# Attention with per-domain queries: the value products put on all four quarters of TensorE, with a new order on ScalarE and VectorE

### What is the reference?

```python
F, E, H, D = 50, 64, 2, 8          # positions, features, heads, domains
idx = domain_ids - 1
keys   = einsum('bfe,eo->bfo', inputs, W_key)
values = einsum('bfe,eo->bfo', inputs, W_Value)
querys = einsum('bfe,beo->bfo', inputs, W_Query_domains[idx])
# two heads of 32
scores = einsum('bihd,bjhd->bhij', q, k) / sqrt(32)
attn = softmax(scores, axis=-1)
out = einsum('bhij,bjhd->bihd', attn, v).reshape(b, f, e)
out = relu(out + einsum('bfe,eo->bfo', inputs, W_Res))
mean, var = mean(out, -1), mean(square(out - mean), -1)
out = (out - mean) * rsqrt(var + 1e-6) * ln_scale[idx][:, None, :] + ln_bias[idx][:, None, :]
```

### Which lines change?

The value products of a chunk go to all four quarters: pairs 0 to 2 use the upper rows, pairs 3 and 4 the lower rows, and the two samples of a pair the two halves of the columns. The value weights lie on both halves of the partitions, in both head orders. The results lie in the two banks of `t`, beside its halves; so the eviction of `t` waits for the value products that follow it as well (`v_mm`). The bank that this frees, and the one of `xt`, hold a lump of five input transposes: two lumps in place of three, and the second is turned after the values of step 3 and evicted at the end of that step. On ScalarE the exponential stands ahead of the evictions of the values. On VectorE the layer-norm jobs `scaled` (u = 0 and 4) and `squares` (u = 1) stand ahead of the softmax sum.

```diff
-XT_LUMPS = [(0, 4), (4, 3), (7, 3)]
+XT_LUMPS = [(0, 5), (5, 5)]
+V_PAIRS = [(0, 1, 2), (3, 4)]
+V0, T1 = 512 - 3 * E, 512 + 2 * E
...
+        ps_tv = ps_t2[:, :, :].rearrange("p a c -> p (a c)")
+        ps_xt = ps_t2[:, 2:4, :]
+        ps_v = ps_tv[:, V0:T1].rearrange("p (q e) -> p q e", e=E)
...
+                    if u == 0 and "out" in on:
+                        scaled(t - 13, 1)
+                    if u == 1 and "ln" in on:
+                        squares(k, 0)
+                    if u == 4 and "ln" in on:
+                        scaled(k, 0)
                     if lagged(on, u, 2):
...
-                    if u == 0 and "out" in on:
-                        scaled(t - 13, 1)
-                    if u == 1 and "ln" in on:
-                        squares(k, 0)
-                    if u == 4 and "ln" in on:
-                        scaled(k, 0)
...
                         act.wait_ge(S["t_mm"], c + 1)
+                        ge(act, S["v_mm"], c)
...
-                    if "xt" in on and u == 3:
-                        x_out(t, 1, on)
                     if lagged(on, u, 1):
                         c, b = chunk(t, u, 1), (u - 1) % U
+                        act.wait_ge(S["sub_done"], c + 1)
+                        nc.scalar.activation(e_sb[0:TOK, b, :, 0:F], e_sb[0:TOK, b, :, 0:F], ACT.Exp
+                                             ).then_inc(S["e_exp"], 1)
                         act.wait_ge(S["v_mm"], c + 1)
...
-                        act.wait_ge(S["sub_done"], c + 1)
-                        nc.scalar.activation(e_sb[0:TOK, b, :, 0:F], e_sb[0:TOK, b, :, 0:F], ACT.Exp
-                                             ).then_inc(S["e_exp"], 1)
+                    if "xt" in on and u == 3:
+                        x_out(t, 1, on)
...
-                        for q in range(PC):
-                            for s in range(2):
-                                k = slice(s * E, (s + 1) * E)
-                                last = nc.tensor.matmul(ps_v[s * E:s * E + F, q * E:(q + 1) * E],
-                                                        xbd[k, b, q, s, :], wv[k, :], start=True, stop=True)
+                        for i in range(3):
+                            for r in range(2):
+                                for e in range(2):
+                                    if i < len(V_PAIRS[r]):
+                                        q, k = V_PAIRS[r][i], slice(r * E, (r + 1) * E)
+                                        xs = xbd[k, b, q, e, :] if r == e else xsw[k, b, q, :]
+                                        last = nc.tensor.matmul(ps_v[e * E:e * E + F, q, :], xs, wv[k, e, :],
+                                                                start=True, stop=True)
                         last.then_inc(S["v_mm"], 1)
+                    if "xt" in on and u == 3:
+                        x_turn(t, 1)
```

More of the change, by code:

```diff
@@ L124, in sem @@
             return ctx.enter_context(nc.semaphore(name))
-        ps_s, ps_pt, ps_v, ps_y, ps_bk, ps_xt = (
+        ps_s, ps_pt, ps_y, ps_bk = (
             ctx.enter_context(nc.psum_tensor(n, [P, 512], F32))
-            for n in ("ps_s", "ps_pt", "ps_v", "ps_y", "ps_bk", "ps_xt"))
-        ps_t2 = ctx.enter_context(nc.psum_tensor("ps_t2", [P, 2, 512], F32))
+            for n in ("ps_s", "ps_pt", "ps_y", "ps_bk"))
+        ps_t2 = ctx.enter_context(nc.psum_tensor("ps_t2", [P, 4, 512], F32))
         ps_t = ps_t2[:, 0, :]
-        a_banks = [(ps_t2[:, 1, :], ps_xt), (ps_y, ps_bk)]
+        ps_tv = ps_t2[:, :, :].rearrange("p a c -> p (a c)")
+        ps_xt = ps_t2[:, 2:4, :]
+        ps_v = ps_tv[:, V0:T1].rearrange("p (q e) -> p q e", e=E)
+        a_banks = [(ps_xt[:, 0, :], ps_xt[:, 1, :]), (ps_y, ps_bk)]
         ident = sb("ident", [P, P])
         perm_id = sb("perm_id", [P, P])
-        wv = sb("wv", [P, E])
+        wv = sb("wv", [P, 2, E])
         a_tab = sb("a_tab", [P, D, H, E])
@@ L260, in _ @@
                     c0 = r * E + s * HD
-                    sp.dma_start(wv[s * E:(s + 1) * E, r * HD:(r + 1) * HD],
-                                 w_v[:, h * HD:(h + 1) * HD]).then_inc(S["wvr_in"], 16)
+                    for k in range(2):
+                        sp.dma_start(wv[k * E:(k + 1) * E, s, r * HD:(r + 1) * HD],
+                                     w_v[:, h * HD:(h + 1) * HD]).then_inc(S["wvr_in"], 16)
                     sp.dma_start(wres[s * E:(s + 1) * E, c0:c0 + HD],
@@ L303, in body @@
                     if "front" in on and u == 1:
-                        sp.wait_ge(S["xt_ev"], t // ITS * (ITS * 3))
+                        sp.wait_ge(S["xt_ev"], t // ITS * (ITS * 2))
                         sp.sem_inc(S["sp_go"], 1)
@@ L639, in _ @@
             act.wait_ge(S["act_c"], 2 + D)
-            act.wait_ge(S["wvr_in"], 8 * 16)
+            act.wait_ge(S["wvr_in"], 12 * 16)
             act.sem_inc(S["setup_act"], 1)
@@ L647, in x_out @@
                 f0, nf = XT_LUMPS[g]
-                act.wait_ge(S["xt_mm"], t * 3 + g + 1)
+                act.wait_ge(S["xt_mm"], t * 2 + g + 1)
                 if "lag" in on and g == 0:
@@ L654, in x_out @@
                         act.wait_ge(xb_in[b], (t - 5) * 64)
+                xv = ps_xt[:, :, :].rearrange("p a (f q) -> p q (a f)", f=4)
                 nc.scalar.activation(
                     xt[:, bass.ds(t // ITS % 2 * NP, NP), bass.ds(t % ITS * FI + f0, nf)],
-                    ps_xt[:, 0:nf * NP].rearrange("p (f q) -> p q f", f=nf), ACT.Copy).then_inc(S["xt_ev"], 1)
+                    xv[:, 0:NP, 0:nf], ACT.Copy).then_inc(S["xt_ev"], 1)
             def square(k, s):
@@ L690, in body @@
                         act.wait_ge(S["x_in"], (t + 1) * 32)
-                        ge(act, S["xt_mm"], t * 3)
+                        ge(act, S["xt_mm"], t * 2)
                         nc.scalar.activation(
@@ L705, in body @@
                         x_out(t, 0, on)
-                    if "xt" in on and u == 4:
-                        x_out(t, 2, on)
                     if "front" in on:
@@ L710, in body @@
                         act.wait_ge(S["t_mm"], c + 1)
+                        ge(act, S["v_mm"], c)
                         ge(act, S["s_mm"], c - AGO3[u] + 1)
                         nc.scalar.activation(t_sb[:, b, :, :, :],
-                                             ps_t2[:, :, 0:HW_].rearrange("p r (q i) -> p q r i", q=PC),
+                                             ps_tv[:, 0:2 * T1].rearrange("p (r c) -> p r c", r=2)[:, :, 0:HW_].rearrange(
+                                                 "p r (q i) -> p q r i", q=PC),
                                              ACT.Copy).then_inc(S["t_ev"], 1)
-                    if "xt" in on and u == 3:
-                        x_out(t, 1, on)
                     if lagged(on, u, 1):
                         c, b = chunk(t, u, 1), (u - 1) % U
+                        act.wait_ge(S["sub_done"], c + 1)
+                        nc.scalar.activation(e_sb[0:TOK, b, :, 0:F], e_sb[0:TOK, b, :, 0:F], ACT.Exp
+                                             ).then_inc(S["e_exp"], 1)
                         act.wait_ge(S["v_mm"], c + 1)
@@ L723, in body @@
                             last = nc.scalar.activation(
-                                vbd[r, b, :, :, s, :],
-                                ps_v[r, 0:PC * E].rearrange("p (q h d) -> p q h d", q=PC, h=H), ACT.Copy)
+                                vbd[r, b, :, :, s, :], ps_v[r, :, :].rearrange("p q (h d) -> p q h d", h=H), ACT.Copy)
                         last.then_inc(S["v_ev"], 1)
-                        act.wait_ge(S["sub_done"], c + 1)
-                        nc.scalar.activation(e_sb[0:TOK, b, :, 0:F], e_sb[0:TOK, b, :, 0:F], ACT.Exp
-                                             ).then_inc(S["e_exp"], 1)
+                    if "xt" in on and u == 3:
+                        x_out(t, 1, on)
             over(act, {"first": (0, 1), "xt": XT, "front": FRONT, "seventh": (6, 7),
@@ L773, in x_turn @@
                 f0, nf = XT_LUMPS[g]
-                ge(pe, S["xt_ev"], t * 3 + g)
+                ge(pe, S["xt_ev"], t * 2 + g)
                 for f in range(nf):
-                    last = nc.tensor.transpose(ps_xt[:, f * NP:(f + 1) * NP],
+                    last = nc.tensor.transpose(ps_xt[:, f // 4, f % 4 * P:f % 4 * P + NP],
                                                xint[0:NP, f0 + f, :, :].rearrange("p s e -> p (s e)"),
@@ L823, in body @@
                         last.then_inc(S["s_mm"], 1)
-                    if "xt" in on and u == 3:
-                        x_turn(t, 1)
                     if "front" in on:
@@ L830, in body @@
                             xs = xbd[k, u, :, e, :] if r == e else xsw[k, u, :, :]
-                            last = nc.tensor.matmul(ps_t2[e * E:(e + 1) * E, r, 0:HW_], a_sb[k, u, r ^ e, :], xs,
+                            last = nc.tensor.matmul(ps_tv[e * E:(e + 1) * E, r * T1:r * T1 + HW_], a_sb[k, u, r ^ e, :], xs,
```

(4 more changed lines are left out.)

### Where does the old version spend its time?

How to read it: one execution, slowest core, us unless ns; L and a number is a source line. 1 busy time by engine, 2 the same in 40 slices (tenths; PEclk the granted TensorE clock), 3 DMA queues, 4 the chain that set the end, 5 groups by cost and what they waited for, 6 DMA issues and landing times.

```text
span 8057.1 us, 332122 instructions
## 1 busy us (share of the span) xinstructions
PE 7541.8 (94%) x114183; PEld 6336.5 (79%) x114183; DVE 6243.0 (77%) x10883; ACT 6194.4 (77%) x12559; POOL 5754.3 (71%) x6421
## 2 busy tenths in 40 slices
PE   5999999999999999999999999999999999999995
PEld 4888788788888888888888888888888888888884
DVE  5677777777777777777777777777777777777776
ACT  2787777777777777777777777777777777777774
POOL 1477777777777777777777777777777777777777
PEclk8999999999999999999999999999999999999997
DMA  2455555555555555555555555555555555555553
GB/s 49 123 152 150 147 148 151 149 148 153 148 151 150 149 147 149 154 147 148 151 152 147 152 148 151 146 153 148 150 151 149 148 150 150 151 145 154 150 139 97
DMA packets 2028855, 1166.77 MB, mean 145 GB/s; under 512 B 1607056, under 2 KB 1945112, under 8 KB 2028819
## 3 DMA queue, kind: packets, MB, share of 16 engines
q1 hardware_dynamic: 1921107, 742.45, 36.7%
q0 software_dynamic: 107712, 423.86, 16.6%
HBM read 220.91 MB, written 216.28 MB: 54 GB/s over the span
## 4 chain that ended last, share of the span: by engine, by line
POOL 43%; issue 40%; DVE 8%; PE 5%; POOLq 2%; DMA 1%; ACT 1%; SPq 0%; DVEq 0%; ACTq 0%
POOL n_sb L380 12%; POOL o_sb L384 12%; DVE n_sb L579 6%; POOL e_sb L397 5%; POOL out_y L409 5%; POOL xin L368 4%; POOL nw L442 1%; PE ps_s L819 1%; POOL rstd L449 1%; POOL nw L444 1%; PE ps_y L800 1%; POOL gb_sb L429 1%; PE ps_t L831 1%; POOL x_idx L361 1%; PE ps_v L840 1%
## 5 line engine op out<-in xcount | busy, mean ns | idle before, releaser
L397 POOL TENSOR_TENSOR e_sb<-e_sb,sm 100x500 f32<-100x500 f32 x1650 | 1906.1, 1155 | 1409.5 <-DVE sm L593 1393.2
L819 PE MATMUL ps_s<-xbd,t_sb 128*100 128x100 f32 x16500 | 1856.9, 260 | 185.4 <-DMA xsw<-xt 131.0
L819 PEld LDWEIGHTS ps_s<-xbd,t_sb 128*100 128x100 f32 x16500 | 1586.9, 168 | 291.6 <-issue 216.4
L712 ACT ACTIVATE t_sb<-ps_t 128x500 f32<-128x500 f32 x1650 | 964.3, 584 | 897.5 <-PE ps_t L831 897.5
L605 DVE TENSOR_REDUCE mx<-ps_s 100x10 f32<-100x500 f32 x1650 | 1110.6, 673 | 494.5 <-PE ps_s L819 473.2
L723 ACT ACTIVATE vbd<-ps_v 50x320 f32<-50x320 f32 x3300 | 1418.4, 430 | 38.7 <-PE ps_v L840 19.2
L590 DVE TENSOR_REDUCE sm<-e_sb 100x10 f32<-100x500 f32 x1650 | 1104.9, 670 | 391.0 <-ACT e_sb L728 351.2
L840 PEld LDWEIGHTS ps_v<-wv,xbd 64*50 64x50 f32 x33000 | 1183.1, 124 | 241.1 <-issue 12.4
L800 PE MATMUL ps_y<-pt_sb,vbd 114*64 114x50 f32 x33000 | 1306.5, 226 | 0.0
L800 PEld LDWEIGHTS ps_y<-pt_sb,vbd 114*64 114x64 f32 x33000 | 1097.7, 138 | 211.8 <-issue 3.7
L728 ACT ACTIVATE e_sb<-e_sb 100x500 f32<-100x500 f32 x1650 | 1027.4, 623 | 262.8 <-DVE e_sb L610 228.9
(11 more groups left out here) (109 smaller groups left out, 9956.1 us busy)
## 6 DMA issues: line engine op xcount, KB each, us to landing
yst<-yt SPq DMA_DIRECT2D x330, 625.0 KB
xbd<-xt SPq DMA_DIRECT2D x1320, 125.0 KB
xsw<-xt SPq DMA_DIRECT2D x1320, 125.0 KB
a_sb<-a_tab SPq DMA_DIRECT2D x1650, 64.0 KB, 3.7
xbd<-xt SPq DMA_DIRECT2D x660, 62.5 KB
xsw<-xt SPq DMA_DIRECT2D x660, 62.5 KB
xin<-in_x,x_idx POOLq DMA_INDIRECT x660, 4.0
out_y<-o_sb,o_idx POOLq DMA_INDIRECT x660
```

Source lines behind the costliest of these rows:

```text
L397: nc.gpsimd.tensor_tensor(v, v, r, ALU.mult).then_inc(S["e_norm"], 1)
L819: last = nc.tensor.matmul(ps_s[0:TOK, q * TOK:(q + 1) * TOK], t_sb[:, BUF3[b], q, :, :].rearrange("p r i -> p (r i)"), xbd[:, b, q, :, :]. ...
```

### How fast was the old version?

| What | Before |
|---|---|
| median of three runs | 8062.55 us |
| profiled execution's own time / its span | 8058.88 us / 8057.1 us |
| TensorE matmul (PE) busy | 7541.8 us (94%) |
| VectorE (DVE) busy | 6243.0 us (77%) |
| ScalarE (ACT) busy | 6194.4 us (77%) |
| GpSimd (POOL) busy | 5754.3 us (71%) |
| `t_sb` eviction, ACT L712, mean of one | 584 ns, 1650 times |
| `vbd` eviction of values, ACT L723, mean of one | 430 ns, 3300 times |
| exponential, ACT L728, mean of one | 623 ns, 1650 times |
| maxima, DVE L605, mean of one | 673 ns, 1650 times |
| subtraction, DVE L610, mean of one | 679 ns, 1650 times |

### What was predicted before the run?

The prediction took TensorE to bound the kernel, matmuls busy for 94% of the span. Gains of 570 us less 300 us and 165 us given back made about 105 us less: 7950 us, range 7700 to 8180 us.

### Did it help?

Run time went up by 4.1%.

The changed kernel takes 8396.62 us (median of four runs, 8384.07 to 8406.05), against 8063.18 us of before (median of four runs too): a ratio of 1.0411, 95% interval 1.0393 to 1.0429. It is slower by 333 us.

A forecast was written before the change was run, and what follows sets the result against it.

The forecast's parts named there:

- the gain: In TensorE's stages: shorter value stage, 430 us, plus most of the 143.7 us input-lump wait, together about 570 us less.
- the chain through ScalarE: Scores, maxima, subtraction, exponential, two value evictions, next scores: 4.2 us a step, 300 us back, plus 165 us for VectorE's job.
- VectorE's long layer-norm job: Step u = 0: the 1.64 us job ahead of sum and maxima, put at 0.5 us a round, 165 us back.
- strongest way to the other side: VectorE's job delays maxima 1.64 us, ScalarE delays t's eviction 0.3 us: 300 + 540 + 200 us back; 8500 us worst.
- 430 us from the values: TensorE's value stage: five rounds become three, 0.66 to some 0.40 us, 0.26 us less for each of 1650 chunks.
- the 143.7 us wait for the input lumps: TensorE's largest single wait, for evictions of the input lumps: most of its 143.7 us goes with the third lump.

### Why was the prediction wrong?

The forecast was 7950 us, between 7700 and 8180 us, with a 0.57 chance of faster; the kernel takes 8396.62 us.

**The main cause.** The change is slower because of its two new orders of work, not because of the values on four quarters. With both orders put back the kernel takes 7830.19 us, 232 us less than before. ScalarE's new order, the exponential ahead of the evictions of the values, then costs 332 us (8161.99 us). VectorE's new order, layer-norm jobs ahead of the softmax sum, costs 235 us on top of that, 619 us without it, and 305 us in the kernel before, without the rest of the change. The sum 8063 - 232 + 332 + 235 is 8398 us; it closes because these are differences taken in this order.

In the prediction's terms: the gain was booked at 570 us and is 232, which is 338 us short; the chain through ScalarE was booked at 465 us and costs 332, which is 133 us better; and VectorE's order costs a further 235 us on a path that the prediction did not have.

**The step that failed: which path VectorE's order lies on.** The prediction saw VectorE's long layer-norm job in front of the maxima and priced it at 0.5 us a round, 165 us, in the chain from scores to scores. In front of the maxima the job stood before the change as well; what the move puts behind it is the softmax sum, and the prediction did not follow the sum to its users. The sum's reciprocal feeds GpSimd's multiplication, and TensorE's transposes wait for that: 648.9 us in the profile of the changed kernel, 3.4 us before. The moved jobs hold the sum up in two ways. In step u = 4 VectorE, which takes its instructions in program order, waits for GpSimd's reciprocal deviation while the sum's input lies ready (344.1 us of such waits in the changed kernel, 40.1 us before). In step u = 0 the sum has to wait for the job itself, 2.06 us in one step of the changed kernel, beside GpSimd's own layer-norm work; where GpSimd leaves VectorE alone the same operation takes 0.82 us. With both orders put back and one job alone moved ahead again, the job of u = 4 cost 142 us and the job of u = 0 cost 445 us. In the latter kernel the job took 1.25 us in the step looked at, less than the 1.64 us of the kernel before, so its place ahead of the sum costs this without a longer job; what the 1.25 us in place of 0.82 us add was not measured.

**A cost that the prediction did not have: the clock.** These two kernels with one job moved leave TensorE idle for almost the same time, 781.2 us and 786.9 us, but the second is 303 us slower (291 us between the profiled executions). Against the kernel with both orders put back, the job of u = 4 adds 110 us of idle and 43 us of busy time, the job of u = 0 adds 115 us of idle and 328 us of busy time. In the first, 925 waits of 0.64 us on average stand in front of the transposes; in the second, 390 waits of 1.32 us. Behind a wait of 2.00 us the granted clock was 0.57 for two windows of 2 us, and the scores took 1.86 us in place of 1.12 us. Over the span the mean granted clock fell from 0.984 to 0.931, and TensorE's busy time for the same instructions rose by 285 us.

The length of a wait does not settle it alone: behind a wait of 1.63 us, in the kernel with VectorE's order alone put back, the granted clock stayed at 1.00, and with 437 waits of 1.28 us on average for the evictions of the values that kernel kept a mean of 0.971. Which waits lower the clock stays open.

In the changed kernel the clock is 0.967, against 0.980 with both orders put back, and busy time is 196 us more. With two levels, 1.2 and 2.4 GHz, these means stand for some 553 and 313 us at the lower one; 240 us more at half speed can account for at most some 120 of the 196 us, an estimate from the two clocks and spans. The rest was not taken apart; a part can be matmuls that overlap where there is no wait between them, and are counted singly where there is one. The Trainium skill, "TensorE: Matmul & The Clock Gate", section "HAM oscillation — how this bites in real kernels", tells of a kernel whose groups of matmuls wait for a DMA, so that the clock drops and the next group starts cold. The trace agrees in kind, with 0.57 behind the 2.00 us wait, though the waits of that kernel are longer and are for a DMA.

**The step that held, though its price was made up of wrong parts: the chain through ScalarE.** The prediction closed a chain of scores, maxima, subtraction, exponential, two evictions and the next scores, and gave back 465 us for it, 165 us of that for the VectorE job. With VectorE's old order, where the job still lies in front of the maxima, the measured cost of ScalarE's order is 332 us, and the wait of the scores for the evictions of the values is 559.4 us. In one step with u = 0 of that kernel the chain runs with 0.1 us or less between its links and TensorE waits 1.63 us at its end. So the mechanism was right. The sum is made up differently, though. The maxima of that step started 1.42 us after the scores had ended, right behind the job that the forecast priced at 0.5 us, and the step lasted 5.45 us from scores to scores, where the forecast makes it 4.7 us. And against the kernel with both orders put back, steps from scores to scores (means of 293 rounds of the traces) grew most with u = 4, from 4.60 to 5.15 us, and with u = 0 and 1, the two that the prediction named, only from 4.96 to 5.27 us and from 4.26 to 4.45 us. In the changed kernel the chain shows little (65.2 us of TensorE's waits), because VectorE's order has made the other wait longer: the two orders overlap. Undoing ScalarE's alone made the kernel 53 us slower, 8449.33 us: the sum then waits for a later exponential (363.5 us in place of 48.5 us), which leaves TensorE idle for 19 us more, and its busy time rises by 52 us at a granted clock of 0.954 in place of 0.967.

The prediction's strongest way to the other side had the job delay the maxima by its whole 1.64 us, for 8500 us at the worst and 8250 us if half of it shows. The measured 8396.62 us lies between these two. In one step of the changed kernel the maxima did start 1.80 us after the scores had ended, so this path was there too, mostly hidden behind the longer wait for the normalised scores; the sum's way through GpSimd and the clock were not in it, and that the number came near is in part luck.

**The term that was too large: the gain.** The prediction booked 570 us, 430 us from the values and most of the 143.7 us wait for the input lumps, and let it count nearly in full as long as no new wait stood in its place. The value stage fell from 0.66 to 0.44 us, so 0.22 us in place of 0.26, 363 us for 1650 chunks, and the wait for the lumps did go; together 507 us. Of this only 232 us reach the end. TensorE's busy time fell by 395 us with both orders put back, but its idle time rose from 515.3 to 671.7 us: it now waits 218.0 us for the normalised scores (3.4 us before) and 168.1 us for the subtraction (50.2 us before). By steps, again means of 293 rounds, the one with u = 3, which held the wait for the lumps, fell from 5.57 to 4.56 us, and the one with u = 0 rose from 4.38 to 4.96 us, some 190 us over 330 rounds given back. In this kernel a part of the gain turned into waits for the other engines.

That the values use the quarters at once agrees with the Trainium skill, "TensorEngine Tiling (Array Packing)", section "Key Properties": different tiles can load weights and multiply in parallel. The stage went from 0.66 to 0.44 us for the same ten products.

What stays open: the squares of step u = 1 were not moved alone. By difference (619 - 142 - 445) they would be worth some 32 us, if the parts simply add, which was not tried. The values on four quarters and the two lumps were not tried apart either. Why the step with u = 0 grows with both orders put back, the runs do not show.

### What carries over to other kernels?

Before a job is moved ahead of another on an engine that runs its instructions in program order, follow the delayed one to all its users, through the other engines, and ask what the moved job itself waits for: here the sum's user two engines further on set the pace. Undo the parts of a bundled change one by one and together, since two reorderings can hide each other's cost: each put back alone gave 8162 and 8449 us, both together 7830 us. Compare idle time, busy time and granted clock of TensorE between runs: two kernels here with 781 and 787 us of idle time are 303 us apart, with mean clocks of 0.984 and 0.931.

### What did the runs show of the hardware that was not expected?

The clock's share in the cost was not expected: 285 us of busy time between two kernels with almost equal idle time, as told above. A wait of 2.00 us was followed by a granted clock of 0.57, one of 1.63 us in another kernel by 1.00. VectorE's product of two operands in on-chip memory (125x640) took 0.82 us alone and 1.25 to 2.06 us beside GpSimd's element-wise work. The Trainium skill, "GPSIMD Engine Reference", section "Specifications", says that GpSimd shares its SBUF interfaces with VectorE, with contention for VectorE's instructions with two SBUF inputs; the durations agree with it, though no run took GpSimd's work away.
